# Second norm's rows normalised, transposed by DMA and kept in DRAM by the first stage, in a one-core decoder kernel

**Profiler page.** How to read it: one execution, slowest core, us unless ns; L and a number is a source line. 1 busy time by engine, 2 the same in 40 slices (tenths; PEclk the granted TensorE clock), 3 DMA queues, 4 the chain that set the end, 5 groups by cost and what they waited for, 6 DMA issues and landing times. The chain is left out here.

```text
span 1318.2 us, 20433 instructions
## 1 busy us (share of the span) xinstructions
PE 1279.0 (97%) x7084; PEld 665.0 (50%) x7084; DVE 810.4 (61%) x1980; ACT 571.0 (43%) x1408; POOL 519.6 (39%) x529
## 2 busy tenths in 40 slices
PE   5999999999999999999999999999996999999997
PEld 2455455445545545554554554455453555555553
DVE  5766358427436743733763474285685888888875
ACT  5543234314324422431432343144395666666662
POOL 1324304403421430431243044034205777777764
PEclk9999999999999999999999999999998999999999
DMA  9700110110011011011001101102210111111111
GB/s 329 249 1 1 32 64 1 32 65 1 12 27 58 2 32 66 1 25 68 6 1 32 65 1 32 65 1 78 62 54 9 47 51 59 56 57 57 51 39 41
DMA packets 62742, 63.63 MB, mean 48 GB/s; under 512 B 42544, under 2 KB 43312, under 8 KB 60592
## 3 DMA queue, kind: packets, MB, share of 16 engines
q1 hardware_dynamic: 61776, 62.24, 15.3%
q10 hardware_dynamic: 864, 0.08, 0.0%
HBM read 36.09 MB, written 16.78 MB: 40 GB/s over the span
## 5 line engine op out<-in xcount | busy, mean ns | idle before, releaser
L70 PE MATMUL bank<-xT,in_w 128*128 128x512 f16 x512 | 194.8, 380 | 2.2 <-issue 2.1
L72 PE MATMUL bank<-xT,in_w 128*128 128x512 f16 x512 | 194.7, 380 | 0.0
L71 PE MATMUL bank<-xT,in_w 128*128 128x512 f16 x512 | 194.6, 380 | 0.0
L1072 POOL TENSOR_TENSOR hsum<-hh 128x512 f32<-128x512 f32 x8 | 10.2, 1272 | 316.2 <-DVE hh L943 316.2
L1072 POOL TENSOR_TENSOR hsum<-hsum,hh 128x512 f32<-128x512 f32 x48 | 61.1, 1272 | 175.0 <-DVE hh L943 175.0
L815 ACT ACTIVATE work<-bank 128x512 f16<-128x512 f32 x64 | 37.3, 582 | 170.3 <-PE bank L72 170.3
L837 ACT ACTIVATE hT<-hh 128x512 f16<-128x512 f32 x64 | 40.3, 630 | 140.8 <-DVE hh L943 140.8
L947 DVE SCALAR_TENSOR_TENSOR hT<-hh,hT 128x512 f16<-128x512 f32 x64 | 73.9, 1154 | 44.5 <-ACT hT L837 44.5
L70 PE MATMUL bank<-hT,conv_fc_w 128*128 128x512 f16 x256 | 97.0, 379 | 0.0
L71 PE MATMUL bank<-hT,conv_fc_w 128*128 128x512 f16 x256 | 97.0, 379 | 0.0
L72 PE MATMUL bank<-hT,conv_fc_w 128*128 128x512 f16 x256 | 97.0, 379 | 0.0
(11 more groups left out here) (255 smaller groups left out, 3259.5 us busy)
## 6 DMA issues: line engine op xcount, KB each, us to landing
xs<-in_x_dram SPq DMA_DIRECT2D x8, 1024.0 KB, 5.3
x_scratch<-xs SPq DMA_DIRECT2D x8, 1024.0 KB, 3.9
out_dram<-xs SPq DMA_DIRECT2D x32, 256.0 KB, 2.0
xs<-x_scratch SPq DMA_DIRECT2D x24, 256.0 KB, 3.0
stage<-in_fc_wT_dram SPq DMA_DIRECT2D x2, 1024.0 KB, 9.4
raw<-in_out_wT_dram SPq DMA_DIRECT2D x2, 1024.0 KB, 13.6
raw<-in_cproj_w_dram SPq DMA_DIRECT2D x2, 1024.0 KB, 14.5
stage<-in_in_wT_dram SPq DMA_DIRECT2D x2, 1024.0 KB, 6.9
```

The source lines that it names most:

```text
L70: pe.matmul(out, l_hi, r_hi, start=start and n == 0, stop=False)
L71: pe.matmul(out, l_hi, r_lo, start=False, stop=False)
L72: mm = pe.matmul(out, l_lo, r_hi, start=False, stop=stop and n == last)
L1072: pool.tensor_tensor(hsum[:, :], first_h, hh[:, g % 2, :], ALU.add)\
```

**Starting point.**

- time, median of three runs: 1319.35 us
- profiled execution: its own time / its span: 1320.04 / 1318.2 us
- TensorE matmul busy (PE): 1279.0 us (97%)
- VectorE busy (DVE): 810.4 us (61%)
- ScalarE busy (ACT): 571.0 us (43%)
- GpSimd busy (POOL): 519.6 us (39%)
- mean granted TensorE clock: 0.991
- moved by DMA: 63.63 MB

**Reference program.**

```python
x = x + L0_attn(_layernorm(x))        # in_proj, grouped causal conv, silu gate, layernorm, fc, silu, cproj, out_w
x = x + L0_xattn(_layernorm(x), ctx)  # cross attention, 64 keys, 8 heads
x = x + L0_ffn(_layernorm(x))         # router over 8 experts with a capacity, one shared We

def _layernorm(x, eps=1e-05):
    return (x - mean(x)) / sqrt(var(x) + eps)
```

**Patch.** After a tile's rows are final, VectorE takes their statistics at once. In the next tile's channel loop ScalarE normalises them (iterations 0 to 3), GpSimd makes the low parts, the DMA transposes them into `mT`, which is idle then, and the result is stored to DRAM (`x2t_scratch`). The load of the following rows into `xs` now waits until all four sub-blocks are normalised, and the statistics of these rows move to iterations 5 to 8. The last stage loads each tile's transposed rows into one of two buffers; the last tile's rows, which have no next tile, are normalised and DMA-transposed in the first steps of the last stage. The last stage's own second norm and its transposes go.

```diff
+    x2t_dram = nc.dram_tensor("x2t_scratch", (B * HALVES, P, 2, KD, TILE), F16).ap()
...
+        def rows_of(t):
+
+            return max(2 * t - 1, 0) if isinstance(t, int) else 2 * t - 1
+
+        def rows2_of(t):
+
+            return 2 * t + 2 if not isinstance(t, int) or t < TILES - 1 else 2 * t + 1
+
+        def transpose_x(sp, n, s, dst):
+
+            sp.wait_ge(xl_done, SUBS * n + s + 1)
+            sp.sem_inc(sp_go, 1)
+            for q in range(2):
+                sp.dma_start(dst[:, q, :, s * P:(s + 1) * P], xhl[:, s % 2, q, :], transpose=True)\
+                  .then_inc(xt_landed[s % 2], 16)
+
+        def xt_all(eng, n):
+
+            for q in range(2):
+                eng.wait_ge(xt_landed[q], XT_PER_TILE * n + XT_PER_TILE)
...
+        def normalise_x(act, n, half, s):
             if s == 0:
+                act.wait_ge(nb_done, n + 1)
+            at_least(act, xl_done, SUBS * n + s - 1)
+            at_least(act, xt_landed[s % 2], XT_PER_TILE * n + 32 * (s // 2))
...
-            def tile(b, half, rows):
+            def tile(b, half, rows, first=False):
                 t = HALVES * b + half
+                if not first:
+                    sp.wait_ge(x1_done, SUBS * t)
+                    sp.sem_inc(sp_go, 1)
+                    sp.dma_start(x1_dram[t - 1], xs[:, 1 - half, :, :]).then_inc(x1_stored, 16)
+                    for s in range(2):
+                        transpose_x(sp, 2 * t, s, mT)
+                    sp.wait_ge(x1_stored, 16 * t)
+                    sp.sem_inc(sp_go, 1)
+                    sp.wait_ge(xn_done, SUBS * (2 * t) + SUBS)
+                    sp.sem_inc(sp_go, 1)
+                    sp.dma_start(xs[:, 1 - half, :, :], rows).then_inc(x_landed[1 - half], 16)
+                    for s in range(2, SUBS):
+                        transpose_x(sp, 2 * t, s, mT)
+                    xt_all(sp, 2 * t)
+                    sp.sem_inc(sp_go, 1)
+                    sp.dma_start(x2t_dram[t - 1], mT[:, :, :, :]).then_inc(x2t_stored, 16)
+                sp.wait_ge(ipg, GROUPS * t + GROUPS)
+                sp.sem_inc(sp_go, 1)
+
+            def next_rows(t):
                 for s in range(SUBS):
-                    transpose_x(sp, t + 1, s)
-
-                sp.wait_ge(x1_done, SUBS * t + SUBS)
-                sp.dma_start(x1_dram[t], xs[:, half, :, :]).then_inc(x1_stored, 16)
-                sp.wait_ge(x1_stored, 16 * t + 16)
-                sp.dma_start(xs[:, half, :, :], rows).then_inc(x_landed[half], 16)
-
-            for half in range(HALVES):
-                tile(0, half, x_v[1, half])
+                    transpose_x(sp, 2 * t + 1, s, xT)
+
+            tile(0, 0, None, first=True)
+            next_rows(0)
+            tile(0, 1, x_v[1, 0])
+            next_rows(1)
             with sp.Fori(1, B - 1) as b:
-                for half in range(HALVES):
-                    tile(b, half, x_v[b + 1, half])
-
-            tile(B - 1, 0, x1_dram[0])
+                tile(b, 0, x_v[b, 1])
+                next_rows(HALVES * b)
+                tile(b, 1, x_v[b + 1, 0])
+                next_rows(HALVES * b + 1)
+            tile(B - 1, 0, x_v[B - 1, 1])
+            next_rows(TILES - 2)
+            tile(B - 1, 1, x1_dram[0])
...
+            sp.wait_ge(x2t_stored, 16)
+            sp.dma_start(xT[:, :, :, :], x2t_dram[0]).then_inc(x2t_landed[0], 16)
...
+                at_least(act, x2t_stored, 16 * t)
...
+                    if g < SUBS and not first:
+                        normalise_x(act, 2 * t, 1 - half, g)
                 if last:
                     act.wait_ge(conv_done, TILES * GROUPS)
                     for n in range(3):
                         att_hi(act, n)
-                for s in range(SUBS):
-                    normalise_x(act, t + 1, 1 - half, s)
+                else:
+                    for s in range(SUBS):
+                        normalise_x(act, 2 * t + 1, 1 - half, s)
...
-                    if 2 <= g < 2 + SUBS:
-                        ln_stats(dve, t + 1, 1 - half, g - 2, b + half)
-                    if g == 2 + SUBS:
-                        ln_var(dve, t + 1)
                     if g >= 1:
                         h_part(t, g - 1)
                         h_lo_part(t, g - 1)
+                    if g > GROUPS - SUBS and not last:
+                        if g == GROUPS - SUBS + 1:
+                            dve.wait_ge(x_landed[1 - half], 16 * (b + half + 1))
+                        ln_stats(dve, 1 - half, g - GROUPS + SUBS - 1)
+                if not last:
+                    ln_var(dve, 2 * t + 1)
...
@@ a_dve, end of a tile @@
                     x1_part(t, half, s)
+                    dve.wait_ge(x1_done, SUBS * t + s + 1)
+                    ln_stats(dve, half, s)
+                ln_var(dve, rows2_of(t))
...
@@ a_pool @@
-            def tile(b, half, last=False):
+            def tile(b, half, first=False, last=False):
                 t = HALVES * b + half
+                if not first:
+                    ln_factors(pool, 2 * t)
                 for g in range(GROUPS):
                     n = GROUPS * t + g
                     pool.wait_ge(h_done, n + 1)
+                    if g <= SUBS and g > 0 and not first:
+                        xt_lo_part(pool, 2 * t, g - 1)
                     if g == 0:
...
@@ b_sp @@
+            sp.wait_ge(x2t_stored, 16 * 2)
+            sp.dma_start(x2T[1][:, :, :, :], x2t_dram[1]).then_inc(x2t_landed[1], 16)
+            for q in range(SUBS):
+                transpose_x(sp, ROWS7, q, x2T_last)
+            sp.wait_ge(x1_stored, 16 * TILES)
+            sp.dma_start(xs[:, 1, :, :], x1_dram[1]).then_inc(x_landed[1], 16)
 
             def step(b, k, j):
-                y = j(Y_AT)
+                y, s = j(Y_AT), j(S_AT)
+                if real(s) and s % SUBS == 0 and SUBS <= s < NSUB - 2 * SUBS:
+                    u = s // SUBS + 1
+                    sp.wait_ge(s_done, s)
+                    sp.wait_ge(x2t_stored, 16 * (u + 1))
+                    sp.dma_start(x2T[u % 2][:, :, :, :], x2t_dram[u]).then_inc(x2t_landed[u % 2], 16)
...
@@ b_pe @@
-                    pe.wait_ge(xn2_done, t - AHEAD + 1)
-                    at_least(pe, t2_lo, t - AHEAD)
-                    transpose4(T2_B, xn2[:, (k - T2_AT) % 2, :], t2_tr)
                 if real(s):
                     sb_ = b if k >= S_AT else b - 1
                     if s == 0:
                         pe.wait_ge(p_evac, VW_JOB + 9)
-                    if fresh(s):
-                        pe.wait_ge(t2_lo, s - AHEAD + 1)
-                        rows = x2T[:, (k - S_AT) % 2]
+                    u, q = s // SUBS, s % SUBS
+                    if u == TILES - 1:
+                        if q == 0:
+                            xt_all(pe, ROWS7)
+                        rows = x2T_last[:, :, :, q * P:(q + 1) * P]
                     else:
-                        if s == 0:
-                            xt_all(pe, TILES)
-                        rows = xT[:, :, :, s * P:(s + 1) * P]
+                        if q == 0:
+                            pe.wait_ge(x2t_landed[u % 2], 16 * (u // 2 + 1))
+                        rows = x2T[u % 2][:, :, :, q * P:(q + 1) * P]
...
@@ b_act @@
-                    normalise(l - AHEAD, k % 2, xr[:, (k - LN2_AT) % RING, :], xn2, rs2, nb2, nb2_done, t2_tr, xn2_done)
...
+                    normalise_x(act, ROWS7, 1, s)
...
@@ b_pool @@
+                if t == 0:
+                    ln_factors(pool, ROWS7)
...
-                    factors(l - AHEAD, k % 2, va2, nm2, rs2, nb2, va2_done, nm2_done, rs2_done, xn2_done, nb2_done)
...
+                if real(s) and s < SUBS:
+                    xt_lo_part(pool, ROWS7, s)
...
@@ b_dve @@
-                    stats(l - AHEAD, k % 2, xr[:, slot, :], bn2, mv2, nm2, va2, bn2_done, mv2_done, nm2_done,
-                          va2_done, nb2_done)
-                if fresh(t):
-                    lo_part(t - AHEAD, t2_hi, x2T[:, (k - T2_AT) % 2], T2_B, t2_lo)
```

More of the change, by code:

```diff
@@ L144, in bass_decoder_kernel @@
         resid_done = sem("resid_done")
-        xh_done, xl_done, xt_go = sem("xh_done"), sem("xl_done"), sem("xt_go")
+        xh_done, xl_done, sp_go = sem("xh_done"), sem("xl_done"), sem("sp_go")
         xt_landed = [sem(f"xt_landed{n}") for n in range(2)]
@@ L162, in bass_decoder_kernel @@
         out_done, x1_done, x1_stored = sem("out_done"), sem("x1_done"), sem("x1_stored")
+        x2t_stored = sem("x2t_stored")
+        x2t_landed = [sem(f"x2t_landed{n}") for n in range(2)]
         OUT_BANK = [6, 7, 2, 3]
@@ L168, in bass_decoder_kernel @@
         XT_PER_TILE = 16 * 2 * SUBS // 2
-        def transpose_x(sp, t, s):
-            if s == 0:
[L174 to L184, removed]
@@ L186, in normalise_x @@
-        def normalise_x(act, t, half, s):
-            if s == 0:
-                act.wait_ge(nb_done, t + 1)
-            at_least(act, xl_done, SUBS * t + s - 1)
```

(137 more changed lines are left out.)

**Outcome.** New time over old: 1.047, so slower.

The kernel takes 1380.91 us (median of four runs, 1376.83 to 1385.78) where the kernel before took 1319.44 us beside it: ratio 1.047, 95% interval 1.043 to 1.051, so 61 us slower. The profiled execution took 1376.83 us with a span of 1374.7 us; its mean granted clock was 0.976 against 0.991.

A forecast was written before the change was run, and what follows sets the result against it. TensorE was taken to set the time in both stages. From 1319.4 us, minus 12.3 for transposes, plus 56 for waits, came 1363, said as 1360 because part of the wait may be hidden; range 1338 to 1374.

The forecast's parts named there:

- the last stage's fill: At the start of the last stage: filling it was said to change the time by 2 us either way.
- The waits in the loop: First stage's channel loop: third and fourth normalisations wait for transposes to land, leaving TensorE idle 4.0 us each time.
- 56 us for two waits in each of seven tiles: First stage: 4.0 us of TensorE idle, twice in each of seven tiles, added as a 56 us loss.
- The transposes taken from TensorE: Last stage: 28 groups of four fp32 transposes go, 0.44 us of TensorE each, saving 12.3 us.
- The second normalisation and the statistics: First stage: the 1.4 us normalisation without a transfer wait fits the slack; tile-boundary statistics fit VectorE's idle time.
- the slack: First stage's channel loop: 1.5 us between VectorE ending the projection's low part and TensorE needing it, before the change.
- The rival: Channel loop: transposes land within the slack, TensorE never waits, only the saving remains, 1307 us; faster by over 0.2%: 0.12.

**Why the direction was right and the size was not.**

The main cause of the measured outcome: in the channel loop of the first stage ScalarE must wait for DMA transposes to land before it may normalise the third and the fourth sub-block, because GpSimd makes the low part, without which the transposes can't start, one channel group later than it could. TensorE stands idle behind ScalarE, and its clock falls after each wait. With nothing changed but GpSimd's low part one channel group earlier the kernel took 1318.9 us instead of 1380.9.

The change was meant to save the last stage's transposes, forecast at 12.3 us, and was forecast to cost 56 us of such waits: 1363 us by its sum, said as 1360, at most 1374. The kernel took 1380.9, 17.8 us more than the sum. The step that failed is the last stage's fill, taken as 2 us either way: the last stage gained 5.0 us and not 12.3, so 7.3 us went there, more than in any other term; with it the sum is 1370, inside the range. The first stage lost 61.5 us and not 56, which is 5.5. The median lies 4.1 us above the profiled execution. The rest is under 1 us.

- The waits in the loop: right. It was said that the third and fourth normalisation wait for the landing, and TensorE with them, 4.0 us each. ScalarE waited 4.05 us at the first such place and TensorE 3.99; the chain from h done to the low part of the projection was 8.6 us where 8.5 had been added up.
- 56 us for two waits in each of seven tiles: close as time, wrong as idle time. TensorE idled 41 us in the fourteen places: 4.0 in each first one, 1.1 to 2.6 in each second. The first stage lost more than that because TensorE ran at 1.2 instead of 2.4 GHz for 3.4 or 6.8 us around the end of each first wait (0.63 us for a matmul instead of 0.38). Each of the two channel groups took some 11.3 us instead of 7.2, so 4.1 us were lost at each place, 58 us in all, by a wait at full clock or by a slower clock and a shorter wait.
- No term for the clock: a step that was missing, and luck hid most of it. With one wait left in each tile a wait of 4.0 us cost 6.4 us of the kernel's time. In the changed kernel the group that TensorE went through slowly was the one that had to wait anyway, and the sum came near by that. The clock shows once in the loop: behind one second wait a group took 8.95 us instead of 7.3, which is 1.7 of the 5.5 us. The places at 4.1 instead of 4.0 us are 1.6 more, and the added work, by which the first stage is longer with the low parts early too, 1.9.
- The transposes taken from TensorE, 12.3 us: right in size. With the low parts early and the load moved the last stage was 11.1 us shorter than before, and TensorE was busy 13.8 us less in it.
- The last stage's fill, 2 us either way: the step that failed; it cost 7.3 us. The 1 MB load of the second tile's rows had come to stand behind the last tile's transposes in the DMA queue; GpSimd waited 8.1 us for it and TensorE 6.1 us. With the load moved ahead of the last pair, and the low parts early in both, the kernel took 7.5 us less (1311.4 instead of 1318.9).
- The second normalisation and the statistics fit the slack: right. With the low parts early the whole of the added work lengthened the first stage by 1.9 us.
- The rival, that the transposes would land within the slack and 1307 us remain: wrong for this kernel. The one with the low parts early and the load moved comes within 4 us of it, at 1311.4.

For the profiled execution the sum closes: 1320.0 + 61.5 - 5.0 = 1376.5, measured 1376.8. The other three runs took 1379.4 to 1385.8 at a mean granted clock of 0.969 to 0.973 against 0.976. The share that was not granted, times the span, is 33 us in the profiled run and 43 us in the slowest, which took 9 us longer; so more time at the lower level is the likely reason, but no trace of these runs shows where.

The traces show the clock fall at each of the waits of 4 us: the stretch at the lower level began between 1.5 us before the end of the wait and 1.3 us after it. With the low parts early the first stage has a granted clock of 1.00 from 60 to 950 us. In the Trainium skill, the page "TensorE: Matmul & The Clock Gate", section "HAM oscillation — how this bites in real kernels", says of a kernel whose matmuls wait for DMA in every tile that the wait throttles TensorE again and the next tile starts cold. The traces agree, but for the start: in two of the seven tiles TensorE did 0.8 and 1.3 us of work at full clock first. At the lower level two matmuls of 512 columns start 0.43 us apart (199.12 to 199.55), at the upper 0.215. The same page, section "Wait — 56ns, not 53.3ns?", gives 426.7 and 215.7 ns from start to start at 512 columns, and the trace agrees.

**What to carry to other kernels.**

Where an in-order engine waits for a DMA inside a loop that feeds TensorE, write down how long before the wait the transfer can start; here one channel group (7.2 us) made the difference between 4 us of idle time and none, with the same work. Price a wait of TensorE by its idle time and by what its clock does after it, here 6.4 us for 4.0; and see whether the next stretch of work waits too, as the loss by the clock is then inside that wait (two such groups in a row lost 8.2 us here, not 12.8). When work is moved across a stage, look at what it pushes back in the DMA queue: a load behind transposes that wait for an engine is issued late, whatever its own length.

**What the runs showed of the hardware.**

With a single wait of about 4 us left in each tile TensorE still ran at its lower level for 3.4 or 6.8 us around and after its end, so more than a third of the price of a wait was paid after the wait was over (2.4 of 6.4 us). A shorter wait can do it too: the one of 2.25 us was followed by 3.4 us at the lower level, while those of 2.35, 2.32, 2.55 and 2.70 us in the same kernel were not. A pair of 128x512 fp16 transposes from SBUF to SBUF held the queue 2.50 us, and ScalarE, which waited for it, went on 3.9 us after GpSimd had ended the low part. 22 MB more of DMA traffic, in 95,000 packets instead of 63,000, went by almost unseen: in the kernel with early low parts the first stage, which carries most of it, ended 1.9 us later than before.
